# Moving two groups of SBUF tiles by 640 and 576 bytes in a fused transformer block

**Profiler page.** The page is one execution under the profiler, slowest core; times in us unless marked ns, Lnnn a source line. Parts: engine busy times, 40 slices in busy tenths (PEclk is TensorE's granted clock), DMA queues, the critical chain, the costliest instruction groups (busy, mean ns, idle before and its releaser), DMA issues. The chain is left out here.

```text
span 2207.4 us, 30979 instructions
## 1 busy us (share of the span) xinstructions
PE 2102.2 (95%) x11060; PEld 1541.3 (70%) x11060; DVE 996.1 (45%) x1571; ACT 713.8 (32%) x1312; POOL 762.3 (35%) x473
## 2 busy tenths in 40 slices
PE   6999986799999999998879999999999999999998
PEld 4888864355555555545768888888888888888886
DVE  6575744577777777766971121212212121221211
ACT  2222212455555655572213221222222222222211
POOL 4565541243443434445645321211212112121211
PEclk9999997899999999999989999999999999999999
DMA  7545659877868868323874221211202012120210
GB/s 281 197 154 189 146 165 159 131 108 97 120 95 117 115 94 111 78 97 115 276 239 127 77 91 39 76 43 52 76 29 99 29 48 80 30 98 29 90 38 19
DMA packets 127510, 234.82 MB, mean 106 GB/s; under 512 B 9616, under 2 KB 43696, under 8 KB 126384
## 3 DMA queue, kind: packets, MB, share of 16 engines
q1 hardware_dynamic: 120944, 222.98, 42.4%
q10 hardware_dynamic: 6464, 10.52, 1.4%
HBM read 157.43 MB, written 75.51 MB: 106 GB/s over the span
## 5 line engine op out<-in xcount | busy, mean ns | idle before, releaser
L1644 DVE TENSOR_TENSOR mlp_hid<-gu,mlp_sg 128x512 f32<-128x512 f32 x128 | 88.4, 692 | 785.8 <-ACT mlp_sg L1609 785.8
L1047 ACT ACTIVATE attend_probs<-attend_trans 128x512 f32<-128x512 f32 (+3 forms) x768 | 335.9, 492 | 281.6 <-PE attend_trans L890 278.7
L1609 ACT ACTIVATE mlp_sg<-gu 128x512 f32<-128x512 f32 x128 | 76.6, 599 | 576.5 <-PE gu L1483 563.2
L130 DVE TENSOR_REDUCE top_maxima<-attend_score 128x1 f32<-128x384 f32 (+3 forms) x330 | 196.4, 632 | 106.1 <-PE attend_score L121 105.9
L1483 PE MATMUL gu<-feed_hh,mlp_wg_h 128*128 128x512 f32 x768 | 208.3, 393 | 0.0
L1483 PE MATMUL gu<-feed_hh,mlp_wg_l 128*128 128x512 f32 x768 | 207.1, 392 | 0.0
L1483 PE MATMUL gu<-feed_hl,mlp_wg_h 128*128 128x512 f32 x768 | 206.3, 390 | 0.0
L1477 POOL TENSOR_TENSOR mlp_wd1l<-feed_raw,mlp_wd1h 128x1024 fp32r<-128x1024 f32 x32 | 77.9, 2435 | 310.8 <-ACT mlp_wd1h L1468 309.7
L1089 POOL TENSOR_SCALAR_AFFINE_SELECT attend_probs<-attend_probs 128x512 f32<-128x512 f32 x128 | 81.5, 637 | 293.1 <-ACT attend_probs L1047 293.1
L130 DVE TENSOR_REDUCE top_first<-attend_score 128x1 f32<-128x512 f32 x240 | 155.3, 684 | 34.5 <-PE attend_score L115 33.9
L1477 POOL TENSOR_TENSOR mlp_wd0l<-feed_raw,mlp_wd0h 128x1024 fp32r<-128x1024 f32 x32 | 77.9, 2435 | 259.7 <-ACT mlp_wd0h L1468 259.7
(11 more groups left out here) (191 smaller groups left out, 3971.3 us busy)
## 6 DMA issues: line engine op xcount, KB each, us to landing
feed_raw<-w_downT SPq DMA_DIRECT2D x63, 512.0 KB, 3.7
project_xt<-x SPq DMA_DIRECT2D x8, 1024.0 KB, 5.9
q_hi<-project_r_hi SPq DMA_DIRECT2D x16, 512.0 KB, 2.8
q_lo<-project_r_lo SPq DMA_DIRECT2D x16, 512.0 KB, 3.7
k_hi<-project_r_hi SPq DMA_DIRECT2D x16, 512.0 KB, 2.8
k_lo<-project_r_lo SPq DMA_DIRECT2D x16, 512.0 KB, 3.7
v<-top_v_out SPq DMA_DIRECT2D x32, 256.0 KB, 3.8
attend_vs<-v SPq DMA_DIRECT2D x16, 512.0 KB, 24.7
```

The source lines that it names most:

```text
L130: self.nc.vector.reduce_max(to, scored, AX.X).then_inc(self.unit_read, 1)
L1047: nc.scalar.activation(probs[s % BUFS][:, i, off:], trans[:, (s * HG + i) % RING, off:], ACT.Exp, scale=SCALE).then_inc(exp_done, 1)
L1609: nc.scalar.activation(sg[m][:], gu[m][:, 0], ACT.Silu).then_inc(sg_done, 1)
L1644: nc.vector.tensor_tensor(hid[m][:], gu[m][:, 1], sg[m][:], ALU.mult).then_inc(hid_done, 1)
```

**Timings so far.**

| what | before |
|---|---|
| median of 3 runs | 2205.19 us (2198.23 to 2208.78) |
| the profiled execution's own time | 2209.18 us |
| its span | 2207.4 us |
| mean granted TensorE clock | 0.981 |
| PE busy | 2102.2 us, 95% |
| PEld busy | 1541.3 us, 70% |
| DVE, ACT, POOL busy | 996.1, 713.8, 762.3 us |
| chain that ended last | PE 47% of the span: gate and up (L1483) 31%, down (L1579) 16% |
| gate and up matmuls | 2304 on `wg`, 768 on `first_gu` |
| project matmuls | 1152 of 512 columns (768 in `pair`, 384 in `v_ps`) |
| down matmuls | 1536 |

**Computes.**

```python
h = layernorm(x) * (1 + ca) + sa                  # x: (4, 1024, 512)
q, k, v = rope(heads(h @ Wq.T)), rope(heads(h @ Wk.T)), heads(h @ Wv.T)   # 16 heads of 32
x = x + ga * (causal_softmax(q @ k.T / sqrt(32)) @ v) @ Wo.T
h = layernorm(x) * (1 + cb) + sb
gate, up = split(h @ w_gate_up.T)                 # each (4, 1024, 2048)
x = x + gb * ((silu(gate) * up) @ w_down.T)
```

**Change tried.** Two tiles that nothing reads or writes become larger. In `project` the tile stands behind the weights and ahead of everything that is declared after it, the two buffers of the moving tile `h` among it. In `Feed` it is the first tile from the right, so that all tiles of `Feed` move down by 576 bytes, `h` and `first_gu` together; `wg`, the down weights and the hidden tile stay where they are. Afterwards the bases of weights and moving tiles of the products in `project` and of gate and up agree modulo 1024. No instruction is added, removed or reordered.

```diff
@@ project
-        eps, warm, _ = sb("eps", [P, SUB]), sb("warm", [P, SUB]), sb("margin", [P, 8])
+        eps, warm, _ = sb("eps", [P, SUB]), sb("warm", [P, SUB]), sb("margin", [P, 168])
@@ Feed.__init__
-        sb("margin", [P, 8])
+        sb("margin", [P, 152])
```

**Effect.** The edit saved 0.53% of the run time.

| what | before | after |
|---|---|---|
| median in the runs of the comparison | 2209.3 us (6 runs, 2198.23 to 2210.95) | 2197.49 us (6 runs, 2193.69 to 2200.53) |
| ratio after / before | | 0.9947, 95% interval 0.9929 to 0.9964 |
| the profiled execution's own time | 2209.18 us | 2198.03 us |
| its span | 2207.4 us | 2196.3 us |
| PE busy | 2102.2 us | 2087.5 us |

The change takes off 0.53%, 11.7 us of 2209.3 us; the interval allows 8 to 16 us. It was forecast at 2195 us, 10 us less than the time before, which then stood at 2205.19 us.

The account below looks back on a forecast made before the run. TensorE's matmul pace was taken to bound both touched stages. Gate and up's 5.1 us and project's 5 us made about 10 us off 2205.19 us, so 2195 us, range 2187 to 2204 us.

Parts of the forecast that it names:

- the 0.5% at which the forecast was split almost evenly: Whole kernel: 2195 us is 0.46% below before; faster by over 0.5% given 0.45, within 0.5% 0.50, slower 0.05.
- TensorE sets the time in both stages, so only pace counts: Project and mlp: TensorE is busy throughout at full granted clock, so only a faster matmul pace can gain.
- 2.2 ns for each of 2304 gate and up matmuls, 5.1 us: mlp, products on wg: pace falls from 228.9 ns to first_gu's 226.7 ns, if the base is the reason.
- Down changes little, perhaps by 1 us: mlp, down products: bases agree before and after, so perhaps 1 us changes, at the transitions from wg.
- The projection of q, k and v gains 5 us of at most 7.6 us: Project, 1152 matmuls: 233.3 to 226.7 ns gains at most 7.6 us; 5 us counted for waiting tiles and faster products.
- The doubt that other engines and the DMA made the pace slow there: Project: contention from busier DVE, GpSimd and DMA may keep the pace slow; gain then near 5 us, 2200 us.
- A gain that no wait swallows: Project and mlp: with TensorE busy throughout, no waits are there to swallow a gain; about 10 us together.
- Slower, because operands meet the writes of other engines: 3456 matmuls: operands at the offset of other engines' writes lose 2 ns each, 7 us, 2212 us; slower given 0.05.

**Why the prediction was right in its mechanism, and which term was too small.**

**The main cause.** In a long row of matmuls of 512 fp32r columns, each with its 128x128 weights loaded ahead of it, one starts every 226.7 ns where the bases of weights and moving tile are 0, 256 or 512 bytes apart, and every 229 to 233 ns on average where they are 384 or 576 bytes apart, modulo 1024. The change sets the distance of 384 bytes in the projection of q, k and v and that of 576 bytes in gate and up to 0. By the profiles of eight kernels, the gate, up and down stage gains 8.7 us, without its first 96 matmuls, and the projection about 4.7 us, 13.4 us together; the measured total is 11.7 us, with an interval of 8 to 16 us. That the distance counts, and not where the moving tile lies, was shown from both sides in the gate, up and down stage; in the projection only the moving tile was moved. With the moving tile left in place and the weights moved to agree with it, 48 gate-up and 24 down matmuls took 16.32 us and the kernel 9.5 us less (ratio 0.9957, interval 0.9935 to 0.9978). With the moving tile in its new place and the weights moved away by the old distance, they took 16.49 us as before, and the kernel the old time (0.9995, interval 0.9975 to 1.0014).

**The forecast as a whole.** 10 us were forecast and 11.7 us measured. The time itself, forecast at 2195 us, came out at 2197.5 us, since the kernel before measured 2209.3 us beside it and not the 2205.2 us that the forecast started from. The gain of 0.53%, interval 0.36 to 0.71%, lies on both sides of the 0.5% at which the forecast was split almost evenly, so it decides nothing between the halves.

**TensorE sets the time in both stages, so only pace counts: right.** TensorE is busy for all of 100 to 200 us in the projection and for 899 of the last 907 us, and nothing but the pace changed: the weight loads take 188 ns in both kernels.

**2.2 ns for each of 2304 gate and up matmuls, 5.1 us: right, slightly low.** The forecast compared, inside one trace, weights that shared the base of the moving tile with weights that did not. That pointed at the cause before anything was run; it took the runs with either side moved to show it. The pace fell to the forecast 226.7 ns. A whole block of 48 went from 11.00 us, the mean of 48 blocks, to 10.88 us, and the 48 blocks gain 5.9 us; the stretch read for the forecast left out the first matmuls of the block, which were slower than the rest.

**Down changes little, perhaps by 1 us: this was the term mis-sized.** The bases of weights and moving tiles in down agree before and after, and yet each down block behind a block of the wide gate and up products lost 0.05 us in its first half, 231 ns against 227 ns a matmul. At 47 such blocks that is 2.3 us. Another 0.4 us was lost at the front of the gate and up blocks whose own bases agreed (21.80 us against 21.76 us for 96 matmuls, 7 times) and of the 8 down blocks behind them (0.01 us each). With the 5.9 us this makes 8.6 us for the gate, up and down stage in place of 6.1 us, beside the 8.7 us from the profiles side by side. What the slow fronts have in common is the switch from tiles at one base to tiles at the other. There the first weights of the new block are loaded while the last matmul of the old block reads its moving tile, and these two were 576 bytes apart, though within each block the bases agreed. After the change all bases of the stage agree, and the slow fronts are gone. That explanation fits all eight kernels in this stage; no run tested it alone.

**The projection of q, k and v gains 5 us of at most 7.6 us: right.** The q products went from 233.3 to 226.7 ns a matmul, the k and v products gained less, a tile went from 35.24 to 34.49 us, and the stage's last products begin 4.7 us earlier on average. The doubt that other engines and the DMA made the pace slow there was unfounded: those are as busy after the change, and when the gate and up products, beside which those engines are mostly idle, were set 384 bytes apart, they ran at 233.1 ns too. The size of the loss is not set by the distance alone. At 576 bytes the q products lost 6.6 ns a matmul (233.3 ns), the k products of the same stage 2.3 ns (229.0 ns) and gate and up 2.5 ns (229.2 ns). It is not the stage either, then, and what sets it is not settled.

**A gain that no wait swallows: right as far as the runs can tell.** The move of the projection's h alone gave 3.3 us less, and its interval (ratio 0.9966 to 1.0004) just holds zero. In the first pair of profiles the attention stage seemed to take 3 us back. Over eight profiles that stage takes 633 to 646 us whatever the margins are, with stretches of granted clock near 0.9 in some and 1.00 in others, so what the pair showed is likelier a chance of the clock than an effect of the change. No run held the clock fixed.

**Slower, because operands meet the writes of other engines: did not occur.** The 2304 gate and up matmuls whose bases the change brought together have records of 389 ns at shortest, median and longest. In the projection the median is 389 ns too, with single records up to 445 ns in the q products.

**What is not shown** is what in the chip makes the loss. It looks like the weight load of the next matmul and the moving read of the present one being in each other's way, since the distance between their two addresses decides, and since the slow fronts lie where only those two addresses disagree. But no run took the weight load away. One thing does not fit yet: with the projection's bases 0 bytes apart, the first ten or so k products behind the transposes are slow as well (24 of them in 5.57 us), and 256 bytes apart they are not (5.54 us). The Trainium skill, in "TensorE: Matmul & The Clock Gate", section "Step-by-step: what each phase is for", says that TensorE has two independent SBUF read ports and that loading the next weights takes no read bandwidth from the running matmul. At distances of 0, 256 and 512 bytes the traces do not speak against that, as loads of 188 ns run beside matmuls that start every 226.7 ns; no run shows the pace without a load. At 384 and 576 bytes the traces differ from it, if the load is indeed the reason: the pace depends on both addresses together, and the measurement decides.

**What to carry to other kernels.**

Where TensorE streams matmuls back to back with a weight load for each, compare the pace (starts, not durations) between products whose weights and moving tiles lie at different distances; here a spread of the matmul records, 388 to 398 ns, marked the slow gate and up products and a constant 389 ns the fast ones. If a group is slow, try an unused margin that brings the bases to a distance of 0, 256 or 512 bytes modulo 1024. It costs only the space, and gave back 1 to 3% of the time of such products. Include the tiles of the blocks that run directly before and after, for a switch between bases cost 0.01 to 0.05 us each time. Judge such a change by the pace in the trace: the time of the unchanged kernel moved by 18 us between executions (2199 to 2217 us), more than the gain.

**What the runs showed of the hardware.**

- The pace of fp32r matmuls of 128x128 on 512 columns depends on the distance between the two operands' bases, modulo 1024: 0, 256 and 512 bytes give 226.7 ns; 384 bytes give 233.3 ns in the q products and 233.1 ns in gate and up; 576 bytes give 229.2 ns in gate and up, 229.0 ns in the k products and 233.3 ns in the q products. The distances of 256 and 512 bytes were seen in one execution and one stage each. Other distances were not tried.
- A slow stretch outlasts its start: about ten matmuls whose own operands agree ran at 231 ns behind a block whose tiles lay 576 bytes off theirs, and at 226.7 ns once the tiles of both blocks agreed. At 384 bytes the down block lost less (5.45 us against 5.49 us).
- The time of the attention stage, with the same code in all eight profiles, ranged from 633 to 646 us. The granted clock was at its lower level for 10 us of the shortest and for 23 to 27 us of the five longest.
